# State scan of a fused four-layer network: every fourth drive formed by GpSimd from a copy, and the selection matrix made one stage earlier

## What was changed

`stage_ssm_inputs`, the stage ahead of the scan, makes a row pattern of 32 columns on GpSimd and repeats each column 128 times into `ssm.sel` with one copy. In the scan, the states 2, 6, 10 and 14 of each group (`lent`) get their drive from GpSimd: ScalarE copies spread B from `pb` to `bt`, and GpSimd multiplies `bt` with `ssm.dx`. VectorE does the other twelve states' drives and all scans. `hs` has six buffers in place of four.

```diff
@@ stage_ssm_inputs, gpsimd
                 pool.iota(row[:], pattern=[[0, 1]], base=0, channel_multiplier=1).then_inc(numbered, 1)
+                made = Chain(pool, sel_made)
+                made.step(pool.memset(sel_rows[:], 0.0))
+                for part in range(2):
+                    made.step(pool.affine_select(out=sel_rows[:], in_=sel_rows[:], compare_op=ALU.not_equal, fill=1.0,
+                                                 base=-NS * part, pattern=[[-2 * NS, 2], [-1, NS]],
+                                                 channel_multiplier=1))
+                made.step(pool.tensor_copy(ssm.sel[:].rearrange("p a n m -> p (a n) m"),
+                                           sel_rows[:].unsqueeze(2).to_broadcast([128, 2 * NS, 128])))
@@ stage_ssm_scan
-    R = 4
+    R, RH = 4, 6
...
+        lent = [n for n in range(NS) if n % 4 == 2]
+        own = lambda q, n: KC * (q * (NS - len(lent)) + n - sum(s < n for s in lent))
+        before = lambda q, n: q * len(lent) + sum(s < n for s in lent)
@@ gpsimd
-                made = Chain(pool, sel_made)
-                made.step(pool.memset(sel[:], 0.0))
-                for part in range(2):
-                    made.step(pool.affine_select(out=sel[:], in_=sel[:], compare_op=ALU.not_equal, fill=1.0,
-                                                 base=-NS * part, pattern=[[-2 * NS, 2], [-1, NS], [0, 128]],
-                                                 channel_multiplier=1))
+                def make_drive(q, n):
+                    pool.wait_ge(b_copied, before(q, n) + 1)
+                    for c in range(KC):
+                        u = n * KC + c
+                        need(pool, scanned, q * UN + (u + 1 - R))
+                        pool.tensor_tensor(bx[u % R][:], bt[:], ssm.dx[:, c, q * GT:(q + 1) * GT],
+                                           ALU.mult).then_inc(pool_drive, 1)
                 def body(q, behind):
                     for n in range(NS):
+                        if n + 2 in lent:
+                            make_drive(q, n + 2)
                         for c in range(KC):
...
-                            pool.tensor_tensor(ch[r][:], hs[r][:], ct[n % 2][:], ALU.mult).then_inc(weighed, 1)
+                            pool.tensor_tensor(ch[r][:], hs[m % RH][:], ct[n % 2][:], ALU.mult).then_inc(weighed, 1)
@@ tensor
-                pe.wait_ge(sel_made, 3)
                 def spread(q, n):
-                    need(pe, drive, q * UN + KC * (n - 1))
+                    last = (q, n - 2) if n >= 2 else (q - 1, NS + n - 2)
+                    if last[0] >= 0 and last[1] in lent:
+                        pe.wait_ge(b_copied, before(*last) + 1)
+                    elif last[0] >= 0:
+                        pe.wait_ge(drive, own(*last) + KC)
@@ scalar
                     for n in range(NS):
+                        if n + 1 in lent:
+                            act.wait_ge(b_ready, q * NS + (n + 2))
+                            need(act, pool_drive, KC * before(q, n + 1))
+                            act.activation(bt[:], pb[(n + 1) % 2][:, 0:GT], ACT.Copy).then_inc(b_copied, 1)
                         act.wait_ge(c_ready, q * NS + (n + 1))
@@ vector
-                        dve.wait_ge(b_ready, q * NS + (n + 1))
+                        if n not in lent:
+                            dve.wait_ge(b_ready, q * NS + (n + 1))
                         for c in range(KC):
                             u = n * KC + c
+                            if n in lent:
+                                continue
...
-                            dve.wait_ge(drive, q * UN + (u + 1))
+                            if n in lent:
+                                dve.wait_ge(pool_drive, KC * before(q, n) + c + 1)
+                            else:
+                                dve.wait_ge(drive, own(q, n) + c + 1)
                             dve.wait_ge(decay, q * UN + (u + 1))
-                            need(dve, weighed, q * UN + (u + 1 - R))
-                            dve.tensor_tensor_scan(hs[u % R][:], abar[c][:, 0:GT],
+                            need(dve, weighed, q * UN + (u + 1 - RH))
+                            dve.tensor_tensor_scan(hs[(q * UN + u) % RH][:], abar[c][:, 0:GT],
```

More of the change, by code:

```diff
@@ L25 @@
 EPS = 1e-5
+NS = 16
 def wait_alone(eng, core, sem, value):
@@ L444, in need @@
         eng.wait_ge(sem, value)
-NS = 16
 def stage_ssm_inputs(nc, core, d, ssm):
@@ L458, in stage_ssm_inputs @@
         row, low = st.sb("row", [128, 1], I32), st.sb("low", [128, 1])
+        sel_rows, sel_made = st.sb("sel_rows", [128, 2 * NS]), st.sem("sel_made")
         to_q, to_parts = st.sb("to_q", [128, 1]), st.sb("to_parts", [128, 1])
@@ L561, in stage_ssm_scan @@
 def stage_ssm_scan(nc, core, ssm):
-    R = 4
+    R, RH = 4, 6
     UN = KC * NS
     with Stage(nc, "scan") as st:
-        sel = st.sb("sel", [128, 2, NS, 128], F16)
-        bx, hs, ch = ([st.sb(f"{n}{r}", [128, GT]) for r in range(R)] for n in ("bx", "hs", "ch"))
+        bx, ch = ([st.sb(f"{n}{r}", [128, GT]) for r in range(R)] for n in ("bx", "ch"))
+        hs = [st.sb(f"hs{r}", [128, GT]) for r in range(RH)]
         ct, yt = ([st.sb(f"{n}{r}", [128, GT]) for r in range(2)] for n in ("ct", "yt"))
+        bt, b_copied, pool_drive = st.sb("bt", [128, GT]), st.sem("b_copied"), st.sem("pool_drive")
+        lent = [n for n in range(NS) if n % 4 == 2]
+        own = lambda q, n: KC * (q * (NS - len(lent)) + n - sum(s < n for s in lent))
+        before = lambda q, n: q * len(lent) + sum(s < n for s in lent)
         pb, py = ([st.ps(f"{n}{j}", [128, 512]) for j in range(2)] for n in ("pb", "py"))
@@ L574, in stage_ssm_scan @@
         abar = [st.ps(f"abar{c}", [128, 512]) for c in range(KC)]
-        (sel_made, zeroed, b_ready, c_ready, c_copied, decay, drive, scanned, weighed, summed, y_out, turned,
-         added) = (st.sem(n) for n in ("sel_made", "zeroed", "b_ready", "c_ready", "c_copied", "decay", "drive",
+        (zeroed, b_ready, c_ready, c_copied, decay, drive, scanned, weighed, summed, y_out, turned,
+         added) = (st.sem(n) for n in ("zeroed", "b_ready", "c_ready", "c_copied", "decay", "drive",
                                        "scanned", "weighed", "summed", "y_out", "turned", "added"))
@@ L611, in _ @@
             def _(pe):
-                pe.wait_ge(sel_made, 3)
                 def spread(q, n):
                     cols = bass.ds(q * GT, GT)
-                    need(pe, drive, q * UN + KC * (n - 1))
-                    pe.matmul(pb[n % 2][:, 0:GT], sel[:, 0, n, :], ssm.bc[:, cols], start=True,
+                    last = (q, n - 2) if n >= 2 else (q - 1, NS + n - 2)
[3 more added lines that the diff above has]
+                        pe.wait_ge(drive, own(*last) + KC)
+                    pe.matmul(pb[n % 2][:, 0:GT], ssm.sel[:, 0, n, :], ssm.bc[:, cols], start=True,
                               stop=True).then_inc(b_ready, 1)
                     need(pe, c_copied, q * NS + n)
-                    pe.matmul(pc[:, 0:GT], sel[:, 1, n, :], ssm.bc[:, cols], start=True,
+                    pe.matmul(pc[:, 0:GT], ssm.sel[:, 1, n, :], ssm.bc[:, cols], start=True,
                               stop=True).then_inc(c_ready, 1)
@@ L2623, in block_attention0 @@
         ssm.bc, ssm.a = sb("bc", [128, T], F16), sb("a", [128, KC * NS])
+        ssm.sel = sb("sel", [128, 2, NS, 128], F16)
         with ExitStack() as mid:
```

## The computation

```python
dt = jax.nn.softplus(xn @ W_dt.T + b_dt)
A = -jnp.exp(A_log)
B_in = xn @ W_B.T
C_in = xn @ W_C.T
A_bar = jnp.exp(dt[..., None] * A)
Bx = dt[..., None] * B_in[:, :, None, :] * xn[..., None]

def step(h, inputs):
    a_t, bx_t, c_t = inputs
    h = a_t * h + bx_t
    y_t = jnp.einsum('bn,bdn->bd', c_t, h)
    return (h, y_t)
```

## Where the time went without the edit

| quantity | value |
|---|---|
| median of three runs | 1745.37 us (1745.05 to 1749.2) |
| profiled execution: its own time, its span | 1763.9 us, 1762.2 us |
| mean granted TensorE clock | 0.759 of full |
| busy over the whole span: PE, DVE, ACT, POOL | 67%, 63%, 38%, 27% |
| scans (L718), first and last start | 165.8 us, 363.1 us |
| idle time of DVE ahead of its drives (L710) | 12.2 us, released by PE |
| idle time of POOL ahead of its weighing (L606) | 58.6 us, 41.7 us of it released by a scan |

### Its profile

One profiled execution on the slowest core, in us unless ns is written; L12 is line 12 of the kernel. 1 busy time (PEld: TensorE's weight loads), 2 busy tenths in 40 slices (PEclk: granted clock), 3 DMA queues, 4 the chain that ended last, 5 costly groups with the idle time before them and its releaser, 6 DMA issues. The chain is left out here.

```text
span 1762.2 us, 31725 instructions
## 1 busy us (share of the span) xinstructions
PE 1179.4 (67%) x9862; PEld 837.3 (48%) x9862; DVE 1108.4 (63%) x2311; ACT 677.8 (38%) x1331; POOL 482.7 (27%) x613
## 2 busy tenths in 40 slices
PE   4425787745799957766477661662688887459992
PEld 2212232224677734434257430442577766358881
DVE  4856999966444435567676448886556555455553
ACT  4424656530355532144165220442344444213440
POOL 0044777743444436100010000002322222222213
PEclk9557999975799978869689665885555555559996
DMA  6400000010222322000100001000122221101113
GB/s 207 158 10 0 0 1 0 0 41 2 61 88 88 87 95 81 28 28 1 48 1 1 9 18 54 0 0 22 46 72 71 71 71 49 43 19 41 44 32 99
DMA packets 33817, 78.86 MB, mean 45 GB/s; under 512 B 6824, under 2 KB 22884, under 8 KB 30692
## 3 DMA queue, kind: packets, MB, share of 16 engines
q1 hardware_dynamic: 26800, 58.56, 9.9%
q0 software_dynamic: 6912, 18.88, 3.9%
HBM read 61.38 MB, written 16.04 MB: 44 GB/s over the span
## 5 line engine op out<-in xcount | busy, mean ns | idle before, releaser
L606 POOL TENSOR_TENSOR scan_ch<-scan_hs,scan_ct 128x452 f32<-128x452 f32 x128 | 143.5, 1143 | 58.6 <-DVE scan_hs L718 41.7
L631 PE MATMUL scan_py<-scan_ch,ident 128*128 128x452 f32 x256 | 131.8, 606 | 40.4 <-POOL scan_ch L606 30.8
L718 DVE TENSOR_TENSOR_SCAN scan_hs<-scan_abar,scan_bx 128x452 f32<-128x452 f32 x128 | 132.8, 1077 | 0.6 <-ACT scan_abar L680 0.5
L2312 POOL TENSOR_TENSOR mha_prob_lo<-mha_prob,mha_prob_hi 113x452 f16<-113x452 f32 x64 | 65.4, 1044 | 187.9 <-ACT mha_prob_hi L2478 187.9
L121 PE MATMUL m0x_ph<-m0x_xb,m_w_hi 128*128 128x128 f16 x456 | 103.8, 229 | 0.1
L122 PE MATMUL m0x_ph<-m0x_xb,m_w_hi 128*128 128x128 f16 x456 | 100.2, 221 | 0.0
L123 PE MATMUL m0x_ph<-m0x_xb,m_w_lo 128*128 128x128 f16 x456 | 100.0, 220 | 0.0
L1267 DVE TENSOR_SCALAR m3x_a<-m3x_ph,m3x_b 128x128 f32<-128x128 f32 x184 | 49.7, 342 | 73.8 <-ACT m3x_ah L1239 73.8
L631 PEld LDWEIGHTS scan_py<-scan_ch,ident 128*128 128x128 f32 x256 | 41.3, 195 | 111.0 <-POOL scan_ch L606 99.9
L680 ACT ACTIVATE scan_abar<-ssm_dt,ssm_a 128x448 f32<-128x448 f32 x128 | 80.6, 638 | 23.0 <-DVE scan_hs L718 21.7
L1261 DVE SCALAR_TENSOR_TENSOR m0x_a<-m0x_ph,m0x_b,m0x_gate 128x128 f32<-128x128 f32 x114 | 34.7, 346 | 78.2 <-ACT m0x_gate L1230 57.7
(11 more groups left out here) (698 smaller groups left out, 4260.7 us busy)
## 6 DMA issues: line engine op xcount, KB each, us to landing
mha_wbuf<-m3w SPq DMA_DIRECT2D x16, 1024.0 KB, 4.8
tok_wbuf<-m0w SPq DMA_DIRECT2D x15, 768.0 KB, 5.0
m_out<-m0x_yo SPq DMA_DIRECT2D x57, 128.0 KB
m_out<-m3x_yo SPq DMA_DIRECT2D x23, 128.0 KB
m_rows<-m0f_parts SPq DMA_DIRECT2D x4, 448.0 KB
m_rows<-m3f_parts SPq DMA_DIRECT2D x4, 448.0 KB
out<-h SPq DMA_DIRECT2D x4, 448.0 KB
tok_pt_f<-patches SPq DMA_DIRECT2D x1, 1728.0 KB, 8.7
```

What stands on the lines that cost most here:

```text
L606: pool.tensor_tensor(ch[r][:], hs[r][:], ct[n % 2][:], ALU.mult).then_inc(weighed, 1)
L631: pe.matmul(py[c][:, 0:GT], core.ident[:], ch[u % R][:], start=n == 0, stop=n == NS - 1).then_inc(summed, 1)
L718: dve.tensor_tensor_scan(hs[u % R][:], abar[c][:, 0:GT], bx[u % R][:], 0.0, ALU.mult, ALU.add).then_inc(scanned, 1)
L2312: pool.tensor_tensor(prob_lo[g][:], prob[g % 2][:], prob_hi[g][:], ALU.subtract).then_inc(p_low, 1)
```

## Forecast, written ahead of the run

VectorE was taken to set the pace, with waits from the lent drive's place in the orders stalling it. 1745.4 - 11.5 for the earlier matrix + 35 lost in the scan = 1769 us, range 1750 to 1782.

## Timing with the edit

The edit cost 1.2% of the run time.

The median went from 1747.28 us to 1767.88 us; the ratio is 1.0117 (95% interval 1.0092 to 1.0142): 20.6 us or 1.2% slower, a small change but well outside the noise.

The account below looks back on a forecast made before the run.

Parts of the forecast that it names:

- The start: Before the scan's first product: selection matrix built one stage earlier, while GpSimd is otherwise idle, gives back about 11.5 us.
- GpSimd's wait of 2.0 us ahead of the lent drive: In the scan, GpSimd stands still about 2.0 us until TensorE has summed L-3, spread B, and ScalarE copied it.
- VectorE's stalls of 2.7 us ahead of the scan of L and 0.4 ahead of that of L-1: In each four-state cycle, late weighing of L-2 delays C's copy and decay; VectorE stalls 2.7 and 0.4 us.
- The sum: 35 us lost in the scan: Over the scan's 16 cycles, near 14.4 us each against 12.2, the kernel loses 35 us.
- The forecast's own terms, 11.15 of work and 3.1 of stalls: Per four-state scan cycle: VectorE's work falls from 12.2 to 11.15 us, but 3.1 us of stalls are added.
- The rival, 1717 us: In the scan, waits overlap, VectorE stays limit at 11.15 us a cycle; 16 x 1.05 gained beside 11.5; faster: 0.12.

## Afterwards

### Why the prediction was right

**The main cause.** The change is 20.6 us slower because GpSimd's lent drive, and the wait for its input, stand ahead of the weighing of state L-2 (L is a lent state), and VectorE's scan of L hangs on the end of that weighing through C's copy and the decay. (A copy of C has two buffers, so ScalarE may write the one for L only once L-2 has been weighed.) In each cycle of four states VectorE stands still for 3.1 us in the mean (31.8 of 150 us by the waits) to be spared 1.05 us of work. With only GpSimd's product put behind that weighing, and all work kept, the kernel took 1738.2 us, ratio 0.9948 against 1.0117. With the product cut to 4 of 452 columns and every wait kept it took 1734.0 us. With only the earlier selection matrix, and no drive lent, it took 1737.0 us.

**The start: 11.5 us forecast.** The forecast was that a selection matrix built one stage earlier gives back the wait of the first product that reads it. That edit alone gave a ratio of 0.9933 against the kernel before, 12.0 us, with the scan as long as before (197.3 us). The product that first reads it no longer waits about 11.7 us. This step was right in mechanism and size.

**GpSimd's wait of 2.0 us ahead of the lent drive.** A plain cycle is one with no change of group in or just before it. There the trace has 1.93 us, released by ScalarE's copy of B, which waits for TensorE's spread, which comes behind the sum of L-3 in TensorE's list. Spreading B before that sum brought the wait down to 0.78 and the plain cycle from 14.20 to 13.05 us; the kernel took 1749.5 us, ratio 0.9999.

**VectorE's stalls of 2.7 us ahead of the scan of L and 0.4 ahead of that of L-1.** Measured in plain cycles: 2.64 and 0.23; where VectorE adds to `h` in between, the first is 2.06 and the addition fills the rest. The way the first one comes about held too: with a third buffer for C's copy it went. But that kernel still took 1763.4 us, ratio 1.0078, since TensorE's spread for L+1, behind the sum of the late state L-2, then held VectorE 1.1 to 2.0 us. The prediction named one of two waits that hang on the late weighing, the longer one.

**The sum: 35 us lost in the scan.** The forecast took 14.4 us for a cycle of four states against 12.2, over 16 cycles. The scan grew by 31.0 us (228.3 against 197.3): right in kind, and too large by 4. Plain cycles, from the scan of one lent state to that of the next, took 14.20 us after and 12.20 before. The forecast's own terms, 11.15 of work and 3.1 of stalls, give 14.25, close to what was measured; rounding it to 14.4 put 2.4 us too much into the sum. The rest is in what a plain cycle doesn't show. The way from the first scan to the first lent one grew by 0.9 us alone, from 6.11 to 6.97. In three cycles the addition to `h`, 0.6 us before (12.8 us a cycle), costs nothing after, as it falls into the stall (14.2). Against that, the three cycles that end in a new group took 14.6 us, 12.3 before, and the three behind them 15.1, 12.8 to 13.1 before. TensorE sums the older group's last state ahead of most of the new spreads there; in the kernel with B spread sooner, which puts those spreads first, these cycles hardly stand out (13.0 to 13.1, one 13.5).

Forecast 1769, measured 1767.88 us, inside 1750 to 1782. That the two lie within 1.2 us is partly luck: the change was forecast as 23.6 us on a base of 1745.4 and measured as 20.6 on one of 1747.28.

**The rival, 1717 us, with the waits overlapped and VectorE the only limit.** It didn't come about in any order that was run. The best of them, drive after the weighing and three buffers for C's copy, made the scan 192.8 us long against 197.3 without lending, and the kernel took 1736.6 us against 1737.0 with the earlier matrix alone. Of the 17 us that VectorE sheds some 12 are given back inside the scan, in waits of about 0.25 us behind ScalarE's extra copy in each cycle and of up to 2.0 at the changes of group; the shorter scan doesn't show in the median.

**What the prediction didn't have.** TensorE's granted clock fell inside the scan. The windows view, after first and before below it (window, its length, busy us and count of PE, PEld, DVE, ACT and POOL, granted clock, DMA share, GB/s):

```profile
250.00:300.00 50.00, 36.84 (x94) 15.78 (x92) 40.51 (x51) 25.23 (x48) 36.80 (x34) 0.86 0.00 1
```

```profile
250.00:300.00 50.00, 39.04 (x105) 13.84 (x105) 50.00 (x67) 29.29 (x50) 35.90 (x32) 1.00 0.00 1
```

In this stretch before, the clock was full (2.4 GHz). After, TensorE stands idle for 2.6 to 2.9 us in each cycle with no weighed state to sum, and a spread behind that takes up to 0.59 us and not 0.35, so part of the time is at 1.2 GHz:

```profile
188.91 0.59 PE L638 MATMUL scan_pb<-ssm_bc,ssm_sel 128*128 128x452 f16 x1
```

This follows from the stall and doesn't make it: with the drive behind the weighing the granted clock was 0.94 to 0.97 from 200 to 350 us. The Trainium skill (TensorE: Matmul & The Clock Gate, "What's actually happening") says that the unit's activity releases the throttle and idleness brings it back, and the trace agrees. Its price is small. In a plain cycle of 14.2 us the slow spread serves state L+1, whose drive follows the scan of L with no wait of VectorE, and the spread of B that GpSimd waits for took 0.35. The cycles that are longer than 14.2 are so by 4.5 us in all (217.5 - 15 x 14.2); slow sums stand in several of these seven cycles, but six of them also lie at a change of group, and no run parts the two. So, as an estimate, the clock cost at most some 5 us of the 31. The kernel whose product was cut to 4 columns also had windows at 0.90 and ran its plain cycles in 12.3 us.

A slowdown of VectorE and GpSimd by each other, when GpSimd reads more, is ruled out: scans took 1078 ns before and after (median), weighings 1142 and 1143. The Trainium skill (SBUF — State Buffer, "SBUF: two separate sides") lets VectorE block GpSimd's reads where a VectorE instruction has two inputs in SBUF; here the VectorE rows, scan and drive, each read one input from a PSUM tile (`abar`, `pb`), and the unchanged lengths agree.

### What to carry to other kernels

Before an engine with idle time is lent work, look at what stands behind that work in its list, and at who waits for it: 2.2 us of work and 1.9 us of wait put ahead of one weighing cost VectorE 3.1 us of a cycle of 14.5 though GpSimd had the time for both. The place is worth more than the amount, since moving the same product behind that weighing gave back about 30 us. When one wait goes and the time hardly falls, look for the next engine that waits on the same late instruction (here C's copy first, then the spread for the state after), and check whether the part that works alone (here the earlier matrix, 12 us) does better without the rest.

### What was not expected of the hardware

The repeated copy of 32 columns into 4096 took GpSimd 3.6 us, where filling and twice masking the same 4096 columns took 3.5 + 3.8 + 3.8 us. And with TensorE idle for 2.6 to 2.9 us in each cycle of four states, its granted clock from 200 to 350 us was 0.83 to 0.86, where before it was 0.97 to 1.00; its sums took 674 ns in the mean over the scan, 606 before.
